# Expert blocks: who empties the output banks, how many raw weight buffers, and the loop over pairs of blocks written out

**Profile.** How to read it: one execution, slowest core, us unless ns; L and a number is a source line. 1 busy time by engine, 2 the same in 40 slices (tenths; PEclk the granted TensorE clock), 3 DMA queues, 4 the chain that set the end, 5 groups by cost and what they waited for, 6 DMA issues and landing times. The chain is left out here.

```text
span 3755.8 us, 102545 instructions
## 1 busy us (share of the span) xinstructions
PE 3277.4 (87%) x37447; PEld 2568.4 (68%) x37447; DVE 2013.8 (54%) x3828; ACT 1526.8 (41%) x3044; POOL 1099.8 (29%) x935
## 2 busy tenths in 40 slices
PE   8579999999999956999973499888889888898997
PEld 6457777777777745777763377776667777776775
DVE  5135454544545455455451166666666665665665
ACT  3244544544445423333310244444444444444442
POOL 1012222222222211121124433333433433333342
PEclk9789999999999977999965699999999999999998
DMA  4542121221211146122123444443333343344431
GB/s 157 218 144 60 52 61 57 60 60 52 64 60 55 56 157 241 69 82 77 46 97 129 159 139 137 127 149 119 114 127 124 126 147 122 122 135 126 149 114 53
DMA packets 263322, 407.74 MB, mean 109 GB/s; under 512 B 85859, under 2 KB 151524, under 8 KB 248422
## 3 DMA queue, kind: packets, MB, share of 16 engines
q1 hardware_dynamic: 226982, 288.95, 24.1%
q10 hardware_dynamic: 18752, 63.25, 4.4%
q0 software_dynamic: 17280, 51.41, 3.7%
HBM read 288.48 MB, written 121.32 MB: 109 GB/s over the span
## 5 line engine op out<-in xcount | busy, mean ns | idle before, releaser
L1865 PE MATMUL e_bank_k<-e_xt,e_w 128*128 128x512 f32 x1824 | 517.1, 423 | 77.7 <-DVE e_y L2359 45.2
L1865 PEld LDWEIGHTS e_bank_k<-e_xt,e_w 128*128 128x128 f32 x1824 | 336.4, 197 | 162.4 <-issue 95.2
L627 PE MATMUL c_bank_k<-c_cth,c_wk 128*128 128x512 f32 x1536 | 415.2, 412 | 0.8 <-DVE c_vend L920 0.8
L627 PE MATMUL c_bank_k<-c_wv,c_cth 128*128 128x512 f32 x1536 | 413.4, 410 | 0.0
L1794 POOL TENSOR_TENSOR e_w<-e_w,e_w 128x1024 fp32r<-128x1024 f32 x148 | 352.4, 2387 | 147.8 <-ACT e_w L2105 147.8
L788 ACT ACTIVATE c_probs<-c_bank_s,c_negmax 128x257 f32<-128x257 f32 x512 | 236.9, 473 | 288.1 <-DVE c_negmax L874 240.2
L868 DVE COPY c_v<-c_bank_k 128x512 f32<-128x512 f32 x256 | 177.2, 692 | 293.0 <-PE c_bank_k L627 291.1
L627 PEld LDWEIGHTS c_bank_k<-c_cth,c_wk 128*128 128x128 f32 x1536 | 271.1, 189 | 82.7 <-issue 26.3
L627 PEld LDWEIGHTS c_bank_k<-c_wv,c_cth 128*128 128x128 f32 x1536 | 269.4, 188 | 80.4 <-issue 26.0
L1810 POOL DMA_INDIRECT out<-e_y,e_put x76 | 77.9, 1025 | 829.0 <-DVE e_y L2359 702.6
L2155 ACT ACTIVATE e_ex<-e_ex 128x512 f32<-128x512 f32 x304 | 187.5, 629 | 271.5 <-DVE e_ex L2311 271.5
(11 more groups left out here) (246 smaller groups left out, 5788.0 us busy)
## 6 DMA issues: line engine op xcount, KB each, us to landing
e_w<-w SPq DMA_DIRECT2D x74, 1024.0 KB, 5.2
e_vw<-values_scratch SPq DMA_DIRECT2D x152, 256.0 KB, 3.7
c_ct<-ctx_t SPq DMA_DIRECT2D x128, 256.0 KB
rows_scratch<-c_pad ACTq DMA_DIRECT2D x4, 5168.0 KB, 21.0
e_xr<-rows_scratch SPq DMA_DIRECT2D x19, 1024.0 KB, 7.1
values_scratch<-e_vs SPq DMA_DIRECT2D x76, 256.0 KB, 2.2
xn_scratch<-n_xt ACTq DMA_DIRECT2D x16, 1024.0 KB, 5.9
a_xn<-xn_scratch ACTq DMA_DIRECT2D x16, 1024.0 KB
```

Of the source, the lines that this page charges most:

```text
L627: last = nc.tensor.matmul(bank_k[k][:], lhs, rhs, start=(c == 0 and q == 0), stop=(c == CC - 1 and q == 2))
L1865: last = nc.tensor.matmul(bank_k[bank][:], lhs, rhs, start=(c == 0 and q == 0), stop=(c == C - 1 and q == 2))
```

**Old kernel.**

| | before |
|---|---|
| median of 3 runs | 3754.14 us (3747.13 to 3758.15) |
| profiled execution, own time | 3757.51 us |
| its span in the trace | 3755.8 us |
| mean granted clock of PE | 0.928 |
| busy: PE / PEld / DVE / ACT / POOL | 87% / 68% / 54% / 41% / 29% |
| the stretch 2200 to 3650 us | 17 blocks of experts, 85.3 us each |

**Reference program.**

```python
x = x + xattn(layernorm(x), ctx, ctx, ...)     # cross-attention
x = x + attn(layernorm(x), ...)                # self-attention
x = x + ffn(layernorm(x), ...)                 # experts, below

def ffn(x):
    probs = softmax(x @ router_w + router_b)
    _, top2 = top_k(probs, 2)
    out = zeros_like(x)
    for e in range(4):
        member = (top2 == e).any(-1)
        w_tok = where(member, probs[..., e], 0.0)
        order = argsort(~member, stable=True)          # members of the expert first
        xg, wg = take(x, order), take(w_tok, order)
        q, k, v = xg @ wq[e] + bq[e], xg @ wk[e] + bk[e], xg @ wv[e] + bv[e]   # 16 heads of 32
        att = softmax(where(valid, q k^T * 0.5, -1e9))
        y = (att v) @ wo[e] + bo[e]
        out = out.at[order].add(wg * y)
    return out
```

**Change tried.** ACT writes `weight * bank` to `y` early in the slot, POOL adds the gathered row before it stores the result, and DVE keeps the bias alone. Raw weights have two buffers with places of their own in the order of loads and splits. The first weights no longer borrow `ex` and `pt`. The last of the four exponentials of a block comes behind the first copy of new rows. The loop over pairs is written out, so all waits are on constants.

```diff
+    RAW = {QQ: 0, VQ: 1, OQ: 0, KQ: 1}
...
-        k = {QQ: 1, OQ: 2, VQ: 3, KQ: 4}[m]
+        k = {QQ: 1, VQ: 2, OQ: 3, KQ: 4}[m]
...
-        w32 = sb("e_w32", [P, C, D])
+        raw = [sb(f"e_raw{k}", [P, C, D]) for k in range(2)]
...
-            with eng.Fori(0, (SUPS - 3) // 2) as r:
+            for r in range((SUPS - 3) // 2):
                 body(2 * r + 1, 1, r + 1)
                 body(2 * r + 2, 0, r + 1)
...
             def rows_out(s, j, b, use_of):
                 bank, u = use_of
+                m = s * SUP + j
                 need(pool, s_k_free[bank], u + 1)
+                need(pool, s_xb, m + 1)
+                nc.gpsimd.tensor_tensor(y[j % 2][:], y[j % 2][:], x[j % 2][:], ALU.add).then_inc(s_y, 1)
+                need(pool, s_y, m + 1)
                 nc.gpsimd.indirect_dma_start(out_d, bass.IndirectOffsetOnAxis(ap=put[b][:, j:j + 1], axis=0),
...
+                if not first:
+                    result(0)
+                    output_lo(s * SUP - 1)
+                if not last:
+                    w_lo(split_of(s, QQ), QQ)
+                    w_lo(split_of(s, VQ), VQ)
+                if not first:
+                    result(1)
+                output_lo(s * SUP)
+                w_lo(split_of(s, OQ), OQ)
...
+                rows_in(s, 0, b)
+                rows_in(s, 1, b)
+                output_lo(s * SUP + 1)
+                result(2)
+                rows_in(s, 2, b)
+                if not (last or near):
+                    w_lo(split_of(s, KQ), KQ)
+                result(3)
+                rows_in(s, 3, b)
+                output_lo(s * SUP + 2)
...
+            def result(s, j, b, use_of):
+
+                bank, u = use_of
+                need(act, s_k[bank], u + 1)
+                need(act, s_wt, 2 * s + 2)
+                need(act, s_y_out[j % 2], 16 * (2 * s + j // 2))
+                nc.scalar.activation(y[j % 2][:], bank_k[bank][:], ACT.Copy, scale=wt[b][:, j:j + 1])\
+                    .then_inc(s_k_free[bank], 1)
...
                     elif not first:
                         output_hi(s - 1, SUP - 1, use(s - 1, ("o", SUP - 1)))
+                    if j >= 2:
+                        result(s, j - 2, b, use(s, ("o", j - 1)))
...
                         turned(s, j, 1)
+                        if j == 1:
+                            next_weight(OQ, 0)
                         take(0)
                     turned(s, j, 2)
-                    next_weight(0)
+                    if j == 0:
+                        next_weight(QQ, 0)
...
+                    if inputs:
+                        exps(m + 1, range(HG - 1))
+                        take(2)
+                        rows_hi(n + 1, 0, at_t(s, T_X[0]), use(s, ("v", 3)))
+                        exps(m + 1, range(HG - 1, HG))
...
-            def residual(s, j, b, use_of):
-
-                m = s * SUP + j
-                bank, u = use_of
-                need(dve, s_k[bank], u + 1)
-                need(dve, s_xb, m + 1)
-                need(dve, s_y_out[j % 2], 16 * (2 * s + j // 2))
-                nc.vector.scalar_tensor_tensor(out=y[j % 2][:], in0=bank_k[bank][:], scalar=wt[b][:, j:j + 1],
-                                               in1=x[j % 2][:], op0=ALU.mult, op1=ALU.add).then_inc(s_k_free[bank], 1)
```

More of the change, by code:

```diff
@@ L1546, in moe_phase @@
         bias_v = [sb(f"e_bias_v{b}", [P, C]) for b in range(2)]
-        bo = [sb(f"e_bo{b}", [P, D]) for b in range(2)]
+        bo = sb("e_bo", [P, D])
         xr = sb("e_xr", [P, SUP, D])
@@ L1578, in moe_phase @@
         edge = sb("e_edge", [P, 2])
-        zero = sb("e_zero", [HALO, D])
         ei = sb("e_ei", [1, SUPS], I32)
-        w_first = {KQ: w32[:], QQ: ex[:].rearrange("p r g n -> p (r g n)").rearrange("p (c d) -> p c d", c=C),
-                   VQ: pt[:].rearrange("p r g n -> p (r g n)").rearrange("p (c d) -> p c d", c=C)}
         bank_s = [ps(f"e_bank_s{r}") for r in range(HG)]
@@ L1594, in moe_phase @@
         s_zero_out = sem("e_s_zero_out")
-        s_w_first = {m: sem(f"e_s_w_first{m}") for m in (KQ, QQ, VQ)}
-        s_w_in = sem("e_s_w_in")
+        s_w_in = [sem(f"e_s_w_in{m}") for m in range(4)]
         s_w_hi = sem("e_s_w_hi")
@@ L1599, in moe_phase @@
         s_bqk_in = sem("e_s_bqk_in")
+        s_bo_in = sem("e_s_bo_in")
         s_set_in = [sem(f"e_s_set_in{b}") for b in range(2)]
@@ L1626, in moe_phase @@
         s_xb = sem("e_s_xb")
+        s_y = sem("e_s_y")
         s_y_out = [sem(f"e_s_y_out{b}") for b in range(2)]
@@ L1652, in expert, with load_w, load_w_behind, load_bo @@
                 return sp.value_load(ei[0:1, bass.ds(n, 1)], min_val=0, max_val=EXPERTS - 1)
-            def load_w(e, m, q):
-                need(sp, s_w_split, 2 * q)
-                sp.dma_start(w32[:], w_d[e, m]).then_inc(s_w_in, 16)
+            def load_w(e, m):
+                sp.dma_start(raw[RAW[m]][:], w_d[e, m]).then_inc(s_w_in[m], 16)
+            def load_w_behind(e, m, split):
+                need(sp, s_w_split, 2 * split)
+                load_w(e, m)
+            def load_bo(e):
+                sp.dma_start(bo[:], bo_d[e].broadcast_to([P, D])).then_inc(s_bo_in, 16)
             def load_rows(n):
@@ L1674, in load_set @@
                 sp.dma_start(bias_v[b][:], bias_d[e][:, 2, :]).then_inc(s_set_in[b], 16)
-                sp.dma_start(bo[b][:], bo_d[e].broadcast_to([P, D])).then_inc(s_set_in[b], 16)
             def load_bias_qk(e):
@@ L1704, in _ @@
             e0 = expert(0)
[L1705 to L1708, removed]
+            load_w(e0, KQ)
+            load_bias_qk(e0)
+            load_w(e0, QQ)
             load_codes(0)
             load_set(e0, 0, 0)
-            sp.wait_ge(s_const, 3)
-            sp.dma_start(v_d[0:HALO], zero[:]).then_inc(s_zero_out, 16)
-            sp.dma_start(v_d[ROWS + HALO:COMP], zero[:]).then_inc(s_zero_out, 16)
+            load_bo(e0)
+            sp.wait_ge(s_kt0, C + 2)
+            sp.dma_start(v_d[0:HALO], x[0][0:HALO]).then_inc(s_zero_out, 16)
+            sp.dma_start(v_d[ROWS + HALO:COMP], x[0][0:HALO]).then_inc(s_zero_out, 16)
+            load_w_behind(e0, VQ, 1)
             e1 = expert(1)
-            load_w(e1, KQ, 1)
             sp.wait_ge(s_t, 3)
@@ L1718, in _ @@
             load_rows(1)
+            load_w_behind(e1, QQ, 2)
+            load_w_behind(e1, KQ, 3)
+            for g in (2, 3):
+                bank, u = use(-1, ("q", g))
+                sp.wait_ge(s_k_free[bank], u + 1)
+            load_bias_qk(e1)
             for t in range(SUP):
                 store_v(-1, 0, t)
[L1721 to L1725, removed]
+            load_w_behind(e1, VQ, 4)
             sp.wait_ge(s_zero_out, 32)
             load_v(0, 0)
-            load_w(e1, QQ, 4)
             def body(s, b, next_half, first=False, near=False, last=False):
@@ L1733, in body @@
                 load_v(s, 1, last)
-                if last:
[L1735 to L1744, removed]
-                        need(sp, s_k_free[bank], u + 1)
[L1746 to L1767, removed]
+                load_w_behind(e, OQ, split_of(LAST - 1, OQ) if last else split_of(s, QQ))
@@ new lines, in body @@
+                load_v(s, 2, last)
+                if not first:
+                    need(sp, s_xb, SUP * s)
+                    load_bo(e)
+                if last:
+                    load_v(s, 3, last)
+                    return
+                en = expert(n)
+                need(sp, s_t, at_t(s, TURN[1]) + 1)
+                if not first:
+                    bank, u = use(s, ("o", 0))
+                    need(sp, s_k_free[bank], u + 1)
+                if not near:
+                    e2 = expert(n + 1)
+                    load_w_behind(e2, KQ, split_of(s, VQ))
@@ new lines, in body @@
+                load_codes(n)
+                load_set(en, n, 1 - b)
+                if not near:
+                    load_rows(n + 1)
+                    load_w_behind(e2, QQ, split_of(s, OQ))
+                    for g in (2, 3):
+                        bank, u = use(s, ("q", g))
+                        need(sp, s_k_free[bank], u + 1)
+                    load_bias_qk(e2)
+                store_v(s, n, 0)
+                load_v(s, 3)
+                store_v(s, n, 1)
+                store_v(s, n, 2)
@@ L1769, in _ @@
+                load_v(n, 0)
+                store_v(s, n, 3)
+                if not near:
+                    load_w_behind(e2, VQ, split_of(s, KQ))
             bodies(sp, body)
@@ L1776, in _ @@
             nc.gpsimd.memset(isone4[:], 0.0).then_inc(s_const, 1)
-            nc.gpsimd.memset(zero[:], 0.0).then_inc(s_const, 1)
-            pool.wait_ge(s_const, 3)
+            pool.wait_ge(s_const, 2)
             nc.gpsimd.affine_select(out=ident[:], in_=ident[:], compare_op=ALU.not_equal, fill=1.0, base=0,
@@ L1787, in _, with w_lo @@
             pool.wait_ge(s_kt0, C + 2)
-            def w_lo(q, m, src):
+            def w_lo(q, m):
                 for k in range(2):
```

(128 more changed lines are left out.)

**Forecast.** PE was taken to bound the expert blocks; waits of 100 us, slow clock of about 30 and new rows of 10 summed to 140 us, less about a third for new waits: about 100 us saved, 3650 us (3585 to 3715, 8 in 10).

**After the run.** Run time went down by 5.2%.

The changed kernel took 3559.81 us (median; 3557.92 to 3559.91 over four runs) against 3754.14 us; the ratio is 0.9484, 95% interval [0.9465, 0.9502]. The forecast was 3650 us, 3585 to 3715: right in direction, but about half of the gain. One execution of before of 5295 us lay in a disturbed state and is left out of the ratio.

The account below looks back on a forecast made before the run.

Parts of the forecast that it names:

- The slot's engine: Output bank emptied by ACT a few copies into the slot, not DVE at its end: PE's 59.7 us wait goes.
- The loop: Loop over pairs of blocks written out: PE's 26.9 us on issue, once per loop round, goes; no turn left.
- The clock: PE runs slower behind long waits: 1 to 1.5 us each, 17 bank waits and 9 loop turns, about 30 us.
- Value weights: Value weights split a slot earlier: PE's 13.7 us wait for that split over 17 blocks is taken away.
- New rows: First new rows copied one exponential earlier: may save 0.6 us a block, 10 us of the 32.7 us wait.
- New waits, the start and the end: About a third off 140 us as DVE, ACT, POOL chains close up; start some microseconds worse, value weights awaiting a buffer.
- POOL's longer order: Add and value split before output weights' split hold PE in slot 1, 8 us a block: about 3765 us; slower 0.07.

**Why the prediction was right in direction and half in size.**

The step that failed is the price of the loop over pairs of blocks: the prediction put it at its turns, the jumps back at the end of a round, with 26.9 us of issue waits and a little slow clock, some 40 us, and gave the waits for the output bank, 59.7 us, to the engine that empties it. The main cause of the measured outcome is the loop, and within it the waits more than the turns. With the loop alone written out the kernel took 3632.6 us: 122 of the 194 us. With the loop alone put back into the changed kernel it took 3645.6 us, 86 us more than without; so the loop is worth 86 to 122 us and the rest of the change 73 to 109, by which of them comes first. With the loop written out, but each wait left as an instruction of its own with a count behind it, the kernel of before took 3702.2 us. So turns and the working out of register values carry 52 to 56 us, and waits that are instructions of their own 65 to 70 us. Of the first part, 55 us over the 17 blocks, PE's stops at the turns are 26 us, other waits of PE 21 and its busy time 9; what in these last two comes from the turns and what from the registers is open.

**The slot's engine.** The prediction gave the 59.7 us of waiting for the output bank (the PSUM bank of the output projection) to DVE, which empties it late, and expected the move to ACT to end it. The wait did end, but not by that move: with the bank emptied by DVE again, by the operation of before, the changed kernel took 3555.2 us. This is the step that named the wrong cause. The line of the wait names who released the bank, not why it was late. More than half of it (59.7 to 25.8 us) went with the loop alone; half of the rest went with the new order of buffers, splits and gathers, since 12.7 us are left with DVE in its old place. These 12.7 us cost no time that the runs can tell: that kernel does not wait for new rows, which cost 10.2 us in the changed one. Emptying the bank by DVE without the gathered row took 3553.1 us, so neither the engine nor the tie to that row mattered once the rest was in place.

**The loop.** The prediction counted 26.9 us of issue as 9 turns, and wrote that the loop has no turn left. Only 7 of the 9 waits are turns, of 3.4 to 4.5 us, 26.6 us in all; the other two took 0.17 us each. And it left out that every wait on a register is an instruction of its own on its engine. DVE shows it: 0.83 us from one operation to the next that waits for it, against 0.71 us with constants. Such delays on all engines came to PE under other names, most of all as waits for DVE. The profile's instruction counts show how many there are: 102545 before, 98419 written out with the waits apart, 94563 with the loop alone written out.

**The clock.** The estimate was about 30 us, from 1 to 1.5 us behind each of 17 waits for the bank and 9 turns; PE's busy time for the same matmuls fell by 71.8 us. This term was mis-sized. The 1.25 us were the loss on the one half of a product behind a wait of 3.81 us (2.90 against 1.65 us). The lines that follow in the timeline of before show that it goes on:

```profile
2888.49 1.05 PE L1968 MATMUL e_bank_t<-e_ident,e_ex 128*128 128x128 f32 x4
2889.48 0.65 PE L1947 MATMUL e_bank_s<-e_codes_k,e_codes_q 26*64 26x512 bf16 x8
2889.91 1.89 PE L1956 MATMUL e_bank_s<-e_kt,e_qt 32*64 32x128 f32 x64
```

In the changed kernel the same pieces take 0.63, 0.42 and 1.16 us. Together with the half that is 1.25 + 0.42 + 0.23 + 0.73 = 2.6 us behind this wait, the longest for the bank. Stretches of 2 us in the timeline of before show the granted clock (last but two):

```profile
2884.00:2886.00 2.00, 0.20 (x1) 0.23 (x2) 1.31 (x2) 1.06 (x1) 0.00 (x0) 0.70 0.00 0
2886.00:2888.00 2.00, 2.00 (x5) 1.58 (x6) 0.00 (x0) 0.00 (x0) 1.13 (x2) 0.50 0.04 8
...
2892.00:2894.00 2.00, 2.00 (x30) 1.45 (x29) 1.58 (x5) 0.48 (x1) 0.53 (x1) 1.00 0.00 0
```

Behind the wait PE works at 0.50, which is 1.2 of 2.4 GHz, and later at 1.00 again. It does so behind waits for new rows too, which the estimate left out:

```profile
2836.35 0.63 PE L1912 MATMUL e_bank_t<-e_ident,e_xr 128*128 128x128 f32 x4 [2.18 <-DVE e_xt L2302]
2836.74 2.67 PE L1865 MATMUL e_bank_k<-e_w,e_oth 128*128 128x512 f32 x6
```
```profile
2838.00:2840.00 2.00, 2.00 (x8) 1.60 (x7) 0.54 (x1) 0.00 (x0) 0.00 (x0) 0.50 1.04 391
```

In the 17 blocks of before the trace has 31 stretches at 0.50, 123 us together, and half of PE's busy time in them, 57.7 us, is what the slow clock cost. By the last wait ahead of each, 11 stretches belong to the bank (23.8 us) and 7 to turns (11.7 us), together 35.5 us, so that part of the estimate came out near, with fewer drops that cost more each. But 12 belong to new rows (20.7 us), and one to `e_on` (1.5 us). The other 14 us of the 71.8 are not in the granted clock, and what they are is open. With the loop alone written out 6 stretches were left, 10.2 us; after the change the whole stretch is at 1.00.

**Value weights.** Right: the 13.7 us for their split went to 0. What was not seen is that the early split also left DVE alone in slot 2, the third quarter of a block. With idle subtractions added on POOL there, two small DVE operations grew from 0.17 and 0.28 us to 1.36 and 1.84 us and the kernel took 3595.4 us, 29 to 40 us more. Three further waits of PE in before (for the attention's output, scaled and turned, `e_on` and `e_ot`, and for keys, `e_kt`, 20 us in all) were left out of the sum; they went to 0 too.

**New rows.** For the rows of the next block, copied one exponential earlier, 10 us were expected; the wait fell by 22.5 us, of which 16.6 came with the loop alone (32.7 to 16.1).

**New waits, the start and the end.** About 40 us were taken off for them; they were 11.1 us of new waits for ACT, 3.6 us at the start and 4.3 us at the end, 19 in all. The 3.6 us are no more than chance may give: over the five kernels with the changed start, the first block's 64x64 transpose came between 2216.4 and 2224.6 us, over the three with the old one between 2215.4 and 2218.1. POOL's longer order, the way in which it might have ended slower, held PE nowhere in the 17 blocks: POOL was busy 641 of 1237 us there.

Term by term, the waits removed (bank 59.7, issue 26.9, value weights 13.7, new rows 22.5, the three further ones 20.0, and 2.2 us of short gaps), plus 71.8 of PE's busy time, less 19, give 198 us, the difference of the spans.

Open: of the 73 to 80 us between the loop written out alone (3632.6 us) and the kernels with the new order (3553 to 3560 us), POOL's place beside DVE is worth two fifths to a half, if the idle work, which cost 29 to 40 us, stands for the split that ran there; that it does is not shown. The rest, earlier output weights and gathers, was read from the traces and not tried by itself.

**What to carry to other kernels.**

Where several engines meet at semaphores many times within some tens of microseconds, count the waits in a loop as instructions of each engine, not the loop's turns alone; the waits of the busiest engine then shrink under other engines' names. Before an operation is moved to another engine because a wait names it, ask what made that engine late. When waits of some microseconds go, add the slow clock of all the work behind them, not of the first instruction, and count the stretches of slow clock behind every kind of wait, not only behind the one that the change is aimed at.

**What the runs showed of the hardware.**

A wait as an instruction of its own with a count behind it cost DVE 0.11 to 0.12 us between two operations (0.83 against 0.71 us), and all engines' such waits, 3856 of them, together 65 to 70 us of a kernel of 3702 us.

Subtractions of 128x1024 on POOL held DVE's small operations on tables in SBUF: a product of two 128x16 tables took 1.36 us on average instead of 0.165, and a `tensor_scalar` of 128x2 took 1.84 instead of 0.279. With the loop written out alone the second ended with POOL's split, at 2831.38 and 2831.36 us:

```profile
2824.85 4.06 DVE L2265 TENSOR_TENSOR e_wt<-e_mt,e_tb 128x16 f32<-128x16 f32 x1
...
2829.03 2.35 DVE L2272 TENSOR_SCALAR e_edge<-e_tb,e_gain,e_base 128x2 f32<-128x2 f32 x1
```
```profile
2826.49 4.87 POOL L1794 TENSOR_TENSOR e_w<-e_w,e_w 128x1024 fp32r<-128x1024 f32 x2
```

The Trainium skill, page "SBUF — State Buffer", section "Who interferes with whom", says that VectorE and GpSimd share one pair of ports under an exclusive lock; by that rule the loser stands still and does not slow down, and the trace agrees for these operations. In the changed kernel this holding was moved, not ended: the bias operation `e_x` took 2.23 us on average where it took 0.75 before, at places where DVE had idle time, and PE did not wait for it.

A turn of the loop stopped PE for 3.8 us on average (26.6 us over 7), and 3.9 us with the loop put back into the changed kernel (27.3 over 7). What fills the stop is the loop's branch in PE's queue: of its 8 in the kernel before, the last, which leaves the loop, took 76 ns and the 7 that jump back 3.6 to 4.7 us, while those of the other four engines took 40 to 63 ns (DVE's below; min, median and max in ns):

```profile
L1635 PEldq COMPARE_BRANCH  x8: 76/3763/4692, 2405.0 to 3610.3; - x8
L1635 DVEq COMPARE_BRANCH  x8: 55/63/63, 2411.8 to 3617.1; - x8
```

The Trainium skill, page "Advanced Engine Details and Errata", section "Control Flow Timing", gives about 51 ns for a branch and about 108 ns for one that compares; those of the other four engines are near the first figure, PE's jumps back are over 30 times the second, and why PE's alone are long no run here shows.
